# A two-layer decoder on eight cores: GpSimd adds the two weighed states of a step in the second stream's scan, and keys, values and half of a normalisation move

### Which function is being tuned?

```python
def reference(x, ctx_1024, mask_BxS2_bk0, ...):      # x: 32 x 64 x 128
    x = x + _L0_attn_ref(_layernorm(x), ...)          # the scan below
    x = x + _L0_xattn_ref(_layernorm(x), ctx_1024, mask_BxS2_bk0, ...)
    x = x + _L0_ffn_ref(_layernorm(x), ...)           # 8 experts, the best 2
    x = x + _L1_attn_ref(_layernorm(x), ...)
    x = x + _L1_xattn_ref(_layernorm(x), ctx_1024, ctx_1024, ...)
    x = x + _L1_ffn_ref(_layernorm(x), ...)           # 8 experts, the best 2
    return x

# _L0_attn_ref: D_INNER = 256, D_STATE = 16
combined = x @ in_proj_w
u, x_gate = jnp.split(combined, 2, axis=-1)
...                                                    # conv over 3 positions, silu
x_dbl = u @ x_proj_w
delta, b, c = jnp.split(x_dbl, [D_INNER, D_INNER + D_STATE], axis=-1)
delta = jax.nn.softplus(delta @ dt_proj_w + dt_proj_b)
def step(h, inp):
    u_t, d_t, b_t, c_t = inp
    h = jnp.exp(d_t[:, :, None] * a) * h + d_t[:, :, None] * b_t[:, None, :] * u_t[:, :, None]
    y_t = jnp.einsum('bds,bs->bd', h, c_t)
    return (h, y_t)
...
y = (y + u * D_param) * jax.nn.silu(x_gate)
return y @ out_proj_w

# _L0_xattn_ref: 16 heads of 64
kv = cond @ Wkv
k, v = jnp.split(kv, 2, axis=-1)
...
attn = jax.nn.softmax(dots, axis=-1)                   # masked and causal
out = jnp.einsum('bhij,bhjd->bhid', attn, v)
...
return out @ Wo + bo
```

### What does the change do?

In the scan of stream 1, GpSimd now adds the two products of a step after the multiplication, in all steps but the last, and TensorE adds the sum by one matmul in place of two. Keys and values of the context of stream 1 are projected ahead of the other work of that stream, between the first steps of stream 0's scan, into other banks. The second half of the normalisation in the first cross attention is done by VectorE, the first half stays on GpSimd. The turns of all four engines and the list of warming matmuls are new; the cut part of TURNS has only such counts. By the new counts VectorE does the first four steps of stream 1's scan ahead of stream 0's softmax (two before), and GpSimd does Kx of stream 0 (L923) after the last product of stream 1's scan, and not ahead of its last two.

```diff
...
             if s // 2 + 1 < STEPS // 2:
                 steps.append(("spread", t, s // 2 + 1))
         steps += [("scan", t, s), ("weigh", t, s)]
-        if s == STEPS - 1:
+        if t == 0 and s == STEPS - 1:
             steps += [("keys0", t, 0), ("keys0", t, 1)]
         steps.append(("add", t, s))
         if t == 0 and s == STEPS // 2:
...
 def program(t):
 
     steps = []
-    steps += [("steps", t)] + scan(t) + [("gate_y", t), ("values_c", t, 0), ("values_c", t, 1), ("mix", t), ("stats", t, 1), ("norm", t, 1)]
+    if t == 1:
+        steps += [(name, t, j) for name in ("keys0", "values_c") for j in range(2)]
+    steps += [("steps", t)] + scan(t) + [("gate_y", t)]
+    if t == 0:
+        steps += [("values_c", t, 0), ("values_c", t, 1)]
+    steps += [("mix", t), ("stats", t, 1), ("norm", t, 1)]
     steps += [("queries0", t, 0), ("queries0", t, 1), ("scores0", t, 0), ("scores0", t, 1)]
     steps += [("max0", t, 0), ("shift0", t, 0), ("max0", t, 1), ("shift0", t, 1), ("sum0", t, 0), ("sum0", t, 1)]
     steps += [("probs", t, 0, 0), ("probs", t, 0, 1), ("values0", t, 0), ("values0", t, 1), ("out0", t, 0), ("out0", t, 1), ("context", t, 0), ("context", t, 1)]
...
 
 TURNS = {
...
     "gpsimd": (
-        10, 2, 2, 4, 2, 2, 2, 4, 2, 4, 2, 1, 2, 5),
+        9, 3, 1, 1, 2, 4, 4, 4, 2, 4, 2, 2, 2, 4),
     "vector": (
-        10, 1, 4, 2, 7, 6, 5, 1, 1, 1, 1, 2, 6, 4, 1, 1, 2, 2, 9, 4, 2, 1, 2, 4, 1, 3, 2, 1,
+        10, 1, 3, 1, 1, 3, 7, 4, 4, 1, 1, 3, 6, 4, 1, 1, 4, 2, 9, 4, 2, 1, 2, 4, 1, 3, 2, 1,
...
 
 
 WARM = {
-    ("gate_y", 0): 2,
-    ("norm", 1, 2): 1,
-    ("norm", 1, 3): 3,
-    ("out1", 1, 2): 1,
-    ("probs", 0, 0, 0): 4,
-    ("queries0", 0, 0): 4,
+    ("norm", 0, 1): 4,
+    ("norm", 0, 2): 4,
+    ("probs", 0, 0, 0): 2,
+    ("queries0", 0, 0): 5,
     ("scores1", 0, 1, 0): 3,
-    ("scores1", 1, 1, 0): 6,
-    ("turn_out", 0, 2): 1,
-    ("values0", 0, 0): 3,
+    ("scores1", 1, 1, 0): 4,
+    ("turn_out", 0, 2): 3,
 }
 WARM_START, WARM_CONV = 9, 0
 WARM_COLUMNS = 512
...
         yg_ready, mamba_done = by_stream("yg_ready mamba_done")
 
         bias0_ready = signal("bias0_ready")
+        [normed_dve] = by_stream("normed_dve")
         kv0_done, kv0_ready = by_stream("kv0_done kv0_ready")
         cx_done, kx_lin, kx_wide, vx_ready = by_stream("cx_done kx_lin kx_wide vx_ready")
         q0_done, q0_ready, s_done, shifted, exp_done, sum_ready, normed = by_stream(
...
         def norm_bank(l):
             return {1: 0, 2: 3}.get(l, 1)
 
-        def context_bank(j):
-            return (3, 1)[j]
+        def context_bank(t, j):
+            return ((3, 1), (2, 1))[t][j]
 
 
 
         def probs_bank(k):
             return 2 if k == 0 else 0
+
+        def weighed_by(t, s):
+
+            return s + 1 if t == 0 else 2 * s + 1
+
+
+        def summed_by(t, s):
+            return s + 1 if t == 0 else min(2 * s + 2, 2 * STEPS - 1)
 
         def pairs(j):
             return range(j * HP // 2, (j + 1) * HP // 2)
...
                 if j == 0:
                     pe.wait_ge(loaded["keys0"], 32)
                     pe.wait_ge(ctxT_ready, 1)
+                if t == 1:
+                    pe.wait_ge(gate_ready, 1)
+                elif j == 0:
                     pe.wait_ge(bu_done[t], STEPS)
                 else:
                     pe.wait_ge(c_copied[t], STEPS // 2)
                 for i, h in enumerate(pairs(j)):
-                    ins = mm(at(t, context_bank(j))[:, i * P:(i + 1) * P], w_kv0[:, h * P:(h + 1) * P], ctxT[:, cols(t)])
+                    ins = mm(at(t, context_bank(t, j))[:, i * P:(i + 1) * P], w_kv0[:, h * P:(h + 1) * P], ctxT[:, cols(t)])
                 ins.then_inc(kv0_done[t], 1)
 
             def values_of_context(t, j):
                 pe.wait_ge(kv0_ready[t], j + 1)
-                mm(at(t, context_bank(j)), ctxT[:, cols(t)], w_kv0[:, HP * P + j * 512:HP * P + (j + 1) * 512]).then_inc(kv0_done[t], 1)
+                mm(at(t, context_bank(t, j)), ctxT[:, cols(t)], w_kv0[:, HP * P + j * 512:HP * P + (j + 1) * 512]).then_inc(kv0_done[t], 1)
 
             def project_values(b, src, w_qkv, batches):
                 w_v = w_qkv[:, 2 * D:].rearrange("p (h e d) -> p e h d", e=2, d=HD)
...
                     pe.wait_ge(split_ready[t], 1)
                 if g == 0 and t == 1:
                     pe.wait_ge(delta_ready[t], 1)
+                    pe.wait_ge(kv0_ready[t], 4)
                 if g >= 1:
                     pe.wait_ge(bu_done[t], 2 * g)
                 for i in range(2 * PAIR):
...
 
             def add_states(t, s):
 
-                pe.wait_ge(hc_done[t], s + 1)
-                for i in range(PAIR):
+                pe.wait_ge(hc_done[t], summed_by(t, s))
+                pieces = PAIR if t == 0 or s == STEPS - 1 else 1
+                for i in range(pieces):
                     ins = mm(at(t, 0, NC * P), ident, weighed[:, s % RING, i].rearrange("p c t -> p (c t)"), s == 0 and i == 0,
-                             s == STEPS - 1 and i == PAIR - 1)
+                             s == STEPS - 1 and i == pieces - 1)
                 ins.then_inc(y_added[t], 1)
 
             def gate_y(t):
...
 
             def probs(t, k, j):
                 if k == 0:
-                    pe.wait_ge(normed[t], j + 1)
+                    pe.wait_ge((normed, normed_dve)[j][t], 1)
                 else:
                     pe.wait_ge(exp_done[t], 2 * k + j + 1)
                 for i, h in enumerate(pairs(j)):
...
 
             def copy_keys0(t, j):
                 act.wait_ge(kv0_done[t], j + 1)
-                act.copy(KT[:, j * HP // 2:(j + 1) * HP // 2, cols(t)], at(t, context_bank(j)).rearrange("p (h i) -> p h i", i=P)).then_inc(kv0_ready[t], 1)
+                act.copy(KT[:, j * HP // 2:(j + 1) * HP // 2, cols(t)], at(t, context_bank(t, j)).rearrange("p (h i) -> p h i", i=P)).then_inc(kv0_ready[t], 1)
 
             def copy_values0(t, j):
                 act.wait_ge(kv0_done[t], 3 + j)
-                act.copy(V0[:, t, j * 512:(j + 1) * 512], at(t, context_bank(j))).then_inc(kv0_ready[t], 1)
+                act.copy(V0[:, t, j * 512:(j + 1) * 512], at(t, context_bank(t, j))).then_inc(kv0_ready[t], 1)
 
             def decays(t, s):
 
...
 
                 act.wait_ge(c_spread[t], g + 1)
                 if g >= 2:
-                    act.wait_ge(hc_done[t], 2 * (g - 1))
+                    act.wait_ge(hc_done[t], weighed_by(t, 2 * (g - 1) - 1))
                 elif t == 1:
                     act.wait_ge(hc_done[0], STEPS)
                 act.copy(c_copy[:, g % 2].rearrange("p i t -> p (i t)"), at(t, 1)).then_inc(c_copied[t], 1)
...
                     pool.wait_ge(y_added[0], STEPS)
                 c_rows = c_copy[:, s // 2 % 2, s % 2 * PAIR:(s % 2 + 1) * PAIR].unsqueeze(2).to_broadcast([P, PAIR, NC, P])
                 pool.tensor_tensor(weighed[:, s % RING], state[:, s % RING], c_rows, ALU.mult).then_inc(hc_done[t], 1)
+                if t == 1 and s < STEPS - 1:
+                    pool.wait_ge(hc_done[t], weighed_by(t, s))
+                    pool.tensor_tensor(weighed[:, s % RING, 0], weighed[:, s % RING, 0], weighed[:, s % RING, 1], ALU.add).then_inc(hc_done[t], 1)
 
             def sum0(t, j):
-                pool.wait_ge(sum_ready[t], j + 1)
+                if j == 1:
+                    return
+                pool.wait_ge(sum_ready[t], 1)
                 pool.tensor_tensor(rows_of(t, j), rows_of(t, j), of_half(row_sum, t, j).unsqueeze(2).to_broadcast([P, HP, S]), ALU.mult).then_inc(normed[t], 1)
 
             def context(t, k):
...
                 dve.tensor_tensor(at(t, 2).rearrange("p (i c t) -> p i c t", i=PAIR, c=NC), du[:, :, cols(t)].unsqueeze(1).to_broadcast([P, PAIR, NC, P]),
                                   b_rows.unsqueeze(2).to_broadcast([P, PAIR, NC, P]), ALU.mult).then_inc(bu_done[t], 1)
                 if s >= RING:
-                    dve.wait_ge(hc_done[t], s - RING + 1)
+                    dve.wait_ge(hc_done[t], weighed_by(t, s - RING))
                 elif t == 1:
                     dve.wait_ge(hc_done[0], STEPS)
                 dve.wait_ge(bu_done[t], s + 1)
...
             def sum0(t, j):
                 dve.wait_ge(exp_done[t], j + 1)
                 link(dve.reduce_sum(of_half(row_sum, t, j), rows_of(t, j), AX.X))
-                dve.reciprocal(of_half(row_sum, t, j), of_half(row_sum, t, j)).then_inc(sum_ready[t], 1)
+                ins = dve.reciprocal(of_half(row_sum, t, j), of_half(row_sum, t, j))
+                if j == 0:
+                    ins.then_inc(sum_ready[t], 1)
+                else:
+                    link(ins)
+                    dve.tensor_tensor(rows_of(t, j), rows_of(t, j), of_half(row_sum, t, j).unsqueeze(2).to_broadcast([P, HP, S]), ALU.mult).then_inc(normed_dve[t], 1)
 
             def out0(t, j):
                 if j == 0:
```

More of the change, by code:

```diff
@@ L182 @@
     "tensor": (
[4 rows of a table removed]
[4 rows of a table added]
     "scalar": (
```

(23 more changed lines are left out.)

### What does the profiler show before the change?

How to read it: one execution, slowest core, us unless ns; L and a number is a source line. 1 busy time by engine, 2 the same in 40 slices (tenths; PEclk the granted TensorE clock), 3 DMA queues, 4 the chain that set the end, 5 groups by cost and what they waited for, 6 DMA issues and landing times.

```text
span 173.5 us, 3615 instructions; the slowest of 8 cores (167.8 to 173.5 us)
## 1 busy us (share of the span) xinstructions
PE 153.3 (88%) x1385; PEld 123.3 (71%) x1385; DVE 122.5 (71%) x335; ACT 75.5 (44%) x202; POOL 38.1 (22%) x54
## 2 busy tenths in 40 slices
PE   7798189878998989999998799999799999989994
PEld 2376066666584878888997399777449769878994
DVE  0445799987789995777967967787696767447552
ACT  2145896526839883343451044324018235333320
POOL 5200066450437684010405000200300100000000
PEclk9999858999999999999999969999999999999999
DMA  6899999990000000000000000000000000000001
GB/s 157 222 284 400 329 317 390 342 325 18 0 4 0 4 2 0 4 0 0 4 2 0 4 0 0 4 0 2 4 2 0 4 0 0 4 0 0 0 4 30
DMA packets 2195, 12.40 MB, mean 72 GB/s; under 512 B 377, under 2 KB 1026, under 8 KB 1666
## 3 DMA queue, kind: packets, MB, share of 16 engines
q1 hardware_dynamic: 1744, 11.71, 20.4%
q10 hardware_dynamic: 434, 0.47, 0.9%
HBM read 12.04 MB, written 0.13 MB: 70 GB/s over the span
## 4 chain that ended last, share of the span: by engine, by line
PE 46%; issue 20%; DVE 10%; POOL 4%; ACT 0%; POOLq 0%; DVEq 0%
PE ps L441 43%; DVE swept L978 2%; PE ps L609 2%; POOL rstd L892 2%; POOL scores L915 1%; PE ps L455 1%; DVE xn L961 1%; DVE ps L970 1%; DVE row_max L1043 1%; DVE scores L1046 1%; POOL swept L911 1%; DVE V L1024 1%; DVE late L1067 1%; DVE stats L954 1%; POOL x_res L900 0%
## 5 line engine op out<-in xcount | busy, mean ns | idle before, releaser
L441 PE MATMUL ps<-xT,pack_moe 128*128 128x128 f32 x256 | 35.9, 286 | 0.4 <-ACT xT L760 0.4
L441 PEld LDWEIGHTS ps<-xT,pack_moe 128*128 128x128 f32 x256 | 32.6, 199 | 3.1 <-issue 2.9
L911 POOL TENSOR_TENSOR swept<-swept,c_copy 128x512 f32<-128x512 f32 x16 | 20.3, 1269 | 28.5 <-DVE swept L978 28.5
L892 POOL TENSOR_TENSOR rstd<-var_eps,half 128x1 f32<-128x1 f32 x12 | 6.6, 549 | 69.0 <-DVE var_eps L956 69.0
L978 DVE TENSOR_TENSOR_SCAN swept<-decay,ps 128x512 f32<-128x512 f32 x16 | 19.5, 1220 | 2.5 <-ACT decay L782 0.8
L441 PE MATMUL ps<-swept,ident 128*128 128x256 f32 x64 | 18.5, 426 | 3.0 <-POOL swept L911 3.0
L782 ACT ACTIVATE decay<-late,pack_mamba 128x128 f32<-128x128 f32 x64 | 20.1, 393 | 2.3 <-DVE late L1001 2.3
L1160 DVE SCALAR_TENSOR_TENSOR x_res<-ps,gate,x_res 128x128 f32<-128x128 f32 x32 | 11.1, 348 | 11.4 <-PE ps L441 10.7
L441 PEld LDWEIGHTS ps<-swept,ident 128*128 128x128 f32 x64 | 12.1, 208 | 6.3 <-POOL swept L911 5.0
L441 PE MATMUL ps<-pack_moe,pack_front 128*128 128x128 f32 x96 | 14.0, 282 | 0.2
L441 PE MATMUL ps<-pack_moe,swept 128*128 128x128 f32 x96 | 13.9, 281 | 0.0
(11 more groups left out here) (160 smaller groups left out, 259.6 us busy)
## 6 DMA issues: line engine op xcount, KB each, us to landing
pack_moe<-in_moe SPq DMA_DIRECT2D x1, 4120.0 KB, 34.4
pack_moe<-in_moe SPq DMA_DIRECT2D x1, 3076.0 KB, 23.0
pack_attn<-in_attn SPq DMA_DIRECT2D x1, 1088.0 KB, 13.7
pack_keys<-in_keys SPq DMA_DIRECT2D x1, 1024.0 KB, 9.3
pack_attn<-in_attn SPq DMA_DIRECT2D x1, 514.0 KB, 24.5
pack_front<-in_steps SPq DMA_DIRECT2D x1, 512.0 KB, 5.7
pack_attnx<-in_attnx SPq DMA_DIRECT2D x1, 385.0 KB, 14.1
pack_shape<-in_shape SPq DMA_DIRECT2D x1, 326.0 KB, 11.5
```

The source lines that it names most:

```text
L441: return pe.matmul(out_ap, lhsT, rhs, start=start, stop=stop)
L892: pool.tensor_tensor(rstd[:, t:t + 1], var_eps[:, t:t + 1], half[:, t:t + 1], ALU.pow).then_inc(rstd_ready[t], 1)
L911: pool.tensor_tensor(weighed[:, s % RING], state[:, s % RING], c_rows, ALU.mult).then_inc(hc_done[t], 1)
```

### How long did it take before?

| what | value |
|---|---|
| median of three runs | 175.43 us (175.31 to 175.84) |
| time of the profiled execution | 175.26 us |
| span of its slowest core (core 6) | 173.5 us |
| TensorE matmul busy | 153.3 us (88%), 1385 instructions |
| VectorE busy | 122.5 us (71%) |
| ScalarE busy | 75.5 us (44%) |
| GpSimd busy | 38.1 us (22%) |
| TensorE in the chain that ended last | 46% |
| VectorE scan of one step (L978) | 1220 ns, 16 times |
| VectorE inputs of one step (L970) | 693 ns, 16 times |
| GpSimd products of one step (L911) | 1269 ns, 16 times |

### Faster or slower?

Faster: a run takes 2.8% less time than it did.

The changed kernel takes 170.55 us (median of four runs, 170.36 to 170.73) against 175.40 us, a ratio of 0.9724 with a 95% interval of 0.9699 to 0.9749: 4.85 us less. In some runs further down the cores of one die were disturbed; such runs are left out of the times and ratios, and where too few others remain an experiment is read by the spans of single cores.

A forecast was written before the change was run, and what follows sets the result against it. VectorE limits from 44 to 66 us, TensorE from 68 to 93 us. 3.1 us off TensorE's stretch, less 0.8 us for its later start, leaves 2.3 us, some lost later: 173.2 us, range 171.2 to 175.4 us.

The forecast's parts named there:

- a lowered clock: Behind a longer gap ahead of the experts, feared with 1 us delays; would eat the 2.3 us, ending near 176.2 us.
- schedule term: TensorE's stretch from 68 to 93 us: 3.1 us removed against a start 0.8 us later, leaving 2.3 us.
- what the early keys and values free: Keys fill TensorE's hole (1.53 of 6 us busy); values, twice 0.87 us, leave TensorE's own stretch.
- One matmul less in seven steps: In stream 1's scan, some 0.5 us each, 3.5 us off TensorE inside VectorE's stretch; counted as nothing directly.
- the feared backlog: GpSimd, about 2 us a step plus softmax share, falls behind and holds the ring of three and VectorE's scans.
- The transpose ahead of stream 0's experts: Start of TensorE's limiting stretch: comes at about 69.0 instead of 68.2 us, 0.8 us lost.
- 0.69 us more work and 1.1 us fewer waits of VectorE: Before TensorE's stretch: half a normalisation adds 0.69 us to VectorE, the new order removes about 1.1 us of waits.
- the 3.1 that were summed: Removed from TensorE's stretch: values twice 0.87 us, the last step's two matmuls 0.87 us, gating product 0.5 us.
- the gating product of stream 1: Moves ahead of stream 0's transpose, taking 0.5 us out of TensorE's own stretch.
- some of the gain: Part of the 2.3 us should be lost in later waits between the streams; no separate size given.

### Why was the forecast right in direction and too small in size?

**The main cause.** The kernel is 4.85 us faster, 4.65 us in the profiled executions (175.26 to 170.61 us). Of these 3.0 are a shorter schedule at full clock: counted from VectorE's first scan instruction to the end, a core with no lowered clock after 31 us takes 148.4 us where it took 151.4. It comes from the early keys and values of stream 1 together with the new order from the last sum of its scan on: these two (with the warming matmuls of that part), put into the kernel before, brought 2.8 of the 3.0 us. Taking only the early keys and values out of the changed kernel (and the four warming matmuls that stand in the keys' old place) gave back all of it, 151.4 to 151.6 us. The other 1.6 us are TensorE's clock: the core that set the time before had a stretch of 3.4 us at the lower level near 100 us, and took 153.03 us from its first scan; the slowest core after has none and takes 148.36 us. Both slowest cores began their first scan at nearly the same time, 20.47 and 20.54 us, so that 153.03 - 148.36 = 4.67 us is nearly the whole gain.

**The step that failed.** The forecast named a lowered clock only as a possible loss and put at nothing what such a stretch already cost the slowest core before, and what its going would bring back: 1.6 us. Without it the time would have been some 172.2 us, inside the range. Its schedule term, 2.3 us less what later waits would take, was also too small: 3.0 us, as the new order behind 93 us gave 0.7 us and took none.

**Right, but in its size by luck: what the early keys and values free.** The forecast let the keys of stream 1 fill a hole of TensorE at 18 to 22 us, the values leave the stretch from 68 to 93 us where TensorE is the limit, and 2.3 us remain up to its end. The hole is filled (TensorE busy for 3.48 us of 6, before 1.53), and at the transpose that ends this stretch the count from the first scan fell from 72.45 to 70.16 us: 2.29 us. That the two figures meet is luck, as two terms of the sum, told below, were wrong and cancelled.

**Right: the additions are worth nothing.** One matmul less in seven steps was counted at zero, since VectorE is the limit there; it was also taken for 3.5 us of TensorE's busy time, and that was 2.3 us. With both products summed by TensorE again the kernel took 170.76 us, and no core showed a gain or a loss beyond 0.3 us. GpSimd's addition took 0.73 us (0.65 estimated); product and addition, 2.00 us, keep pace with VectorE's 2.04 us a step, so the feared backlog didn't come.

**Two terms wrong that cancelled.** The transpose ahead of stream 0's experts was to come 0.8 us later; counted from the first scan it comes 0.07 us later. The way from the end of stream 1's scan to it grew from 2.60 to 3.77 us, much as summed, but that scan ends 1.10 us earlier, where 0.69 us more work and 1.1 us fewer waits of VectorE had made 0.4 (the half normalisation took 0.91 us, not 0.69). Half of the 1.10 us is a gain that no term held: the early keys delay ScalarE's copy of C, GpSimd waits for it, and just then VectorE makes the mask. The rows are of core 0, before and after, VectorE's mask and GpSimd's product at the same time:

```profile
28.25 1.26 POOL L911 TENSOR_TENSOR swept<-swept,c_copy 128x512 f32<-128x512 f32 x1 [0.84 <-DVE swept L978]
28.39 1.27 DVE L1166 TENSOR_TENSOR bias<-bias,causal 128x256 bf16<-128x256 bf16 x1
```

```profile
30.02 0.29 DVE L1192 TENSOR_TENSOR bias<-bias,causal 128x256 bf16<-128x256 bf16 x1
...
30.28 1.27 POOL L927 TENSOR_TENSOR swept<-swept,c_copy 128x512 f32<-128x512 f32 x1 [1.24 <-PE ps L452]
```

The mask took 1.27 us beside GpSimd's product and 0.29 us without it; 0.5 us of that reach the end of stream 0's scan (17.39 to 16.85 us), and the early keys alone did the same (16.84 us). Of the ten kernels profiled, the five with late keys have the long mask and 17.38 us or so, the five with early keys the short one and 16.84 us or so. On the other side the stretch behind the transpose shrank by 2.36 us (24.69 to 22.33), not by the 3.1 that were summed: the gating product of stream 1, 0.5 us, was said to move ahead of the transpose and stands behind it, at 68.52 us. The other 0.2 us were not traced.

**Missed: the later turns.** The forecast let "some of the gain" be lost behind 93 us. It grew: from the transpose behind stream 0's experts to the end a core took 79.0 us before and 78.2 us after. Each kernel with the new late turns has 78.2 us, also the one without the early keys, and each with the old ones 79.0 us. The trace puts it near 118 us, here in TensorE's timeline of core 0, before and after:

```profile
118.29 0.49 PE L441 MATMUL ps<-pack_attnx,xT 128*128 128x128 f32 x2 [0.36 <-ACT xT L833]
118.62 0.81 PE L441 MATMUL ps<-warm 128*128 128x512 bf16 x3
119.83 0.33 PE L455 MATMUL ps<-ident,xn 128*128 128x128 f32 x1 [0.40 <-DVE xn L961]
```

```profile
118.32 0.33 PE L466 MATMUL ps<-ident,xn 128*128 128x128 f32 x1 [0.19 <-DVE xn L982]
118.49 0.49 PE L452 MATMUL ps<-pack_attnx,xT 128*128 128x128 f32 x2
```

VectorE and TensorE now take the fourth normalisation of stream 1 ahead of stream 0's last attention product, where it came behind this product and three warming matmuls, and its transpose follows that behind stream 0's experts by 27.8 us, not 28.6. Which part of the new order does this was not tried alone.

**Missed: the clock as a gain.** A lowered clock was named only as a danger. That the slowest core already had such a stretch, beyond that at 22 to 30 us, could be read before: windows of that core around 100 us show 0.56 and 0.59. This is the largest error, 1.6 us, and it alone puts the time under the range. In one profiled execution of each kernel, five of eight cores had a stretch after 31 us before, one after. What lets a core escape isn't settled. It is no sure property of a kernel either: one run of the kernel before, beside the experiments, took 172.43 us with no core over 170.6 us; it was not profiled. Filling the early hole with 16 warming matmuls left six of eight cores lowered (175.26 to 176.14 us); the early keys and values without the new turns moved it (six of eight, all right behind the new 1.86 us gap); taking the four warming matmuls out of the changed kernel brought it back to that gap in two of eight.

**Missed: the parts need each other.** The terms were summed as if each stood alone. The early keys and values alone brought 1.0 us (150.4 us from the first scan), the rest of the change alone 0.0 (151.45 us), both 3.0. That 0.0 is itself a balance: without the early keys the transpose behind stream 0's experts came 0.8 us later than in the kernel before, and the new order behind it gave the 0.8 us back. Alone, the early keys turned much of their saving into waits of TensorE of 1.86 and 0.90 us. With the new order from the last sum of stream 1's scan on, which pulls this sum into the gap and the gating product right behind it, it took 148.6 us: 1.0 us less up to the transpose behind the experts, 0.8 us behind it.

### What carries over to other kernels?

Work taken off a busy engine pays only if what stands behind it is ready: look for the wait that appears in its place, and turn the order of the other stream so that its work fills the gap. On eight cores the time is that of the slowest, so compare cores from a common event (here the first scan) before comparing kernels; this separates late loads, the clock and the schedule in one profile. A forecast should ask whether the slowest core before holds a lowered-clock stretch that others don't have, and count its loss as a chance of gain.

### What did the runs show of the hardware?

A VectorE operation of 128x256 bf16 with both inputs in SBUF took 1.27 us while GpSimd was in a product and 0.29 us with GpSimd waiting. In the Trainium skill, "SBUF — State Buffer", section "SBUF: two separate sides", such an operation and a GpSimd operation that reads SBUF take turns on a shared pair of ports, and the second waits for the first to end. The trace agrees: the long mask began 0.14 us behind the product and ended 0.15 us behind it.

In the kernel before, a lowered stretch of 3.4 us cost a core about as much near 36 as near 100 us, both places where TensorE has no slack (busy for 3.41 of 3.5 and 2.00 of 2 us there in a core with the full clock): 152.8 to 153.0 us from the first scan, against 151.4. In the changed kernel one at 59 to 62.5 us, where TensorE is busy for 2.25 of 3.5 us in a core beside it, cost some 0.2 us (148.54 against 148.4). The clock fell also behind much shorter waits than the hole at 18 us: 1.86 us in the kernel with the early keys alone, in six of eight cores. And an early lowering that falls where VectorE is the limit cost nothing: 151.4 us with and without it.
